# A four-layer transformer kernel: four row blocks moved from VectorE and four from ScalarE to GpSimd, and new orders at the attention's end and in the slice attention

### Which function is being tuned?

```python
h = tok(x)                                   # patches, layer norm
h = h + attn(layernorm(h))                   # "attention"
h = h + ffn(layernorm(h))                    # "FFN": attention over 64 learned slices
h = h + window_attn(layernorm(h))
h = h + moe(layernorm(h))

# attn: causal, with a second softmax on scores damped by distance
p_ = softmax(where(mask, scores, -1e32)) * mask
dist = sqrt(clip((p_.sum(-1) - cumsum(p_)) * abs(i - j), 0))
total_effect = clip(exp(dist * -softplus(gammas)), 1e-5, 1e5)
p = softmax(where(mask, scores * total_effect, -1e32))
out = (p @ v) @ out_w.T + out_b

# ffn
w = softmax((x @ W_x @ W_slice + b) / temp)      # tokens to 64 slices, per head
token = (w.T @ fx) / (w.sum(tokens) + 1e-5)
attn = softmax(token @ W_q @ (token @ W_k).T * scale)
out = (w @ (attn @ (token @ W_v))) @ W_out + b_out
```

### What was edited?

1. In the attention, GpSimd shifts blocks 8 to 15 in seven tensor_tensor instructions per sequence (rectangles and small pieces of the triangle); before, VectorE shifted blocks 8 to 11 and ScalarE shifted and exponentiated 12 to 15. All three thirds are now exponentiated by ScalarE at the copy out of PSUM. The upper part of S2 gets its fill value for all blocks from 8 on.
2. At the attention's end the last effects stand straight behind the last logarithms on ScalarE, the first portion of row statistics covers 4 sequences instead of 14, the zero transfers that VectorE waits for have a semaphore of their own, and the order of the last steps is changed on TensorE, ScalarE and VectorE.
3. In the FFN, TensorE transposes the weights behind the slice sums, ScalarE copies them behind the slice inverses and the exponentials, VectorE computes the slice means earlier, and `wT_sb` is waited for between the two halves of `mix`.

The diff, cut to its core:

```diff
--- before.py
+++ after.py
...
@@ -257,7 +257,7 @@
         def one_columns(pool):
             g = nc.gpsimd
             pool.wait_ge(zeroed, 80)
-            g.memset(S2[:, WIDE_OFF[HALF]:WIDE_OFF[LONG]], -NEG)
+            g.memset(S2[:, WIDE_OFF[HALF]:], -NEG)
             for u in range(2):
                 for kb in range(2):
                     at = kb * H * P
...
@@ -832,15 +832,6 @@
                     act.wait_ge(log_steps, b + 1)
                     a.activation(inv, inv, ACT.Exp, scale=-1.0).then_inc(inv_ready.sem, 1)
 
-                def shifted_exponentials(b, u):
-                    act.wait_ge(y_used.sem, y_used.done(b))
-                    act.wait_ge(t_ready.sem, t_ready.done(b, before=1))
-                    for j in range(LONG, NQ):
-                        at = OFF[j] // QB
-                        last = a.activation(S2[:, WIDE_OFF[j]:WIDE_OFF[j] + SPAN[j]], Z[:, OFF[j]:OFF[j] + SPAN[j]],
-                                            ACT.Exp, bias=top2[:, at:at + 1], scale=-1.0)
-                    last.then_inc(s2_ready.sem, 1)
-
                 def probabilities(b, u, thirds):
                     act.wait_ge(pv_ready.sem, pv_ready.done(b, before=2))
                     for c in thirds:
@@ -848,8 +839,7 @@
                         bank = 2 + 2 * ((3 * u + c) % 2)
                         thirds_of = PT[:, u].rearrange("p (k n) -> p k n", k=3 * HALF // 4)
                         mine = thirds_of[:, 0:2] if c == 0 else thirds_of[:, 1 + c:4 + c:2]
-                        a.activation(mine, psum[:, bank:bank + 2, :], ACT.Copy if c == 2 else ACT.Exp,
-                                     scale=1.0 if c == 2 else -1.0).then_inc(p_ready.sem, 1)
+                        a.activation(mine, psum[:, bank:bank + 2, :], ACT.Exp, scale=-1.0).then_inc(p_ready.sem, 1)
 
                 def step(b, u, there):
                     if there(0):
...
@@ -881,6 +870,29 @@
                 g.memset(logit_w[:], 0.0)
                 g.memset(mix_w[:], 0.0)
                 g.memset(vo_w[:], 0.0).then_inc(fold_zeroed, 1)
+                scores_of = Z[:].rearrange("p (n c) -> p n c", c=PAIR)[:, ::-1]
+                least_of = top2[:, 0::PAIR // QB][:, ::-1]
+                shifted_to = S2[:, WIDE_OFF[HALF]:].rearrange("p (n c) -> p n c", c=2 * P)
+
+                def shift(rows, columns):
+
+                    mine = slice(rows.start - HALF, rows.stop - HALF)
+                    keys = slice(columns.start * QB, columns.stop * QB)
+                    return g.tensor_tensor(shifted_to[:, mine, keys], scores_of[:, mine, keys],
+                                           bcast(least_of[:, mine, None], [P, len(rows), len(columns) * QB]), ALU.subtract)
+
+                def step(b, u, there):
+                    pool.wait_ge(y_used.sem, y_used.done(b))
+                    pool.wait_ge(t_ready.sem, t_ready.done(b, before=1))
+                    wait_apart(pool)
+                    shift(range(HALF, NQ), range(0, HALF + 1))
+                    for first, signal in ((HALF, s2_mid), (LONG, s2_ready)):
+                        if first == LONG:
+                            shift(range(first, NQ), range(HALF + 1, LONG + 1))
+                        shift(range(first + 1, first + 2), range(first + 1, first + 2))
+                        shift(range(first + 2, first + 4), range(first + 1, first + 3))
+                        shift(range(first + 3, first + 4), range(first + 3, first + 4)).then_inc(signal.sem, 1)
+                return step
 
             def vector(dve):
                 v = nc.vector
@@ -888,7 +900,6 @@
 
                 def masked_scores(b, u):
                     dve.wait_ge(e_ready.sem, e_ready.done(b, before=2))
-                    dve.wait_ge(y_used.sem, y_used.done(b, before=2))
                     for n, bank in enumerate(BANKS):
                         dve.wait_ge(s_ready.sem, s_ready.done(b, n))
                         wait_apart(dve)
@@ -918,7 +929,7 @@
 
                 def scaled_scores(b, u):
                     st = Steps(dve, shift_steps, 4, b)
-                    dve.wait_ge(s2_mid.sem, s2_mid.done(b, before=1))
+                    dve.wait_ge(s2_short.sem, s2_short.done(b, before=1))
                     dve.wait_ge(s2_ready.sem, s2_ready.done(b, before=1))
                     for n, part in enumerate(PARTS):
                         dve.wait_ge(te_ready.sem, te_ready.done(b, n))
@@ -943,10 +954,6 @@
 
                     for j in range(HALF):
                         shift(j).then_inc(s2_short.sem, 1) if j == HALF - 1 else shift(j)
-                    dve.wait_ge(t_ready.sem, t_ready.done(b, 1, before=1))
-                    for j in range(HALF, LONG):
-                        last = shift(j)
-                    last.then_inc(s2_mid.sem, 1)
 
                 def heads_outputs(b, u):
                     dve.wait_ge(inv_ready.sem, inv_ready.done(b))
...
@@ -1040,10 +1047,11 @@
             def sync(sp, done):
                 zeros = w("x_w", P)[D:P, 0:2 * ROWS]
                 sp.wait_ge(done.sem, done.done(B - 1))
-                for tile in (xT[D:P], VO[D:P], stT[D:P], mixT[D:P], aT[D:P]):
-                    flat = tile.rearrange("p u n -> p (u n)") if len(tile.shape) == 3 else tile.rearrange("p u h g -> p (u h g)")
+                sp.dma_start(xT[D:P].rearrange("p u n -> p (u n)"), zeros).then_inc(x_zeroed, 16)
+                for tile in (VO[D:P], stT[D:P], mixT[D:P], aT[D:P]):
+                    flat = tile.rearrange("p u h g -> p (u h g)")
                     for at in range(0, flat.shape[1], 2 * ROWS):
-                        sp.dma_start(flat[:, at:at + 2 * ROWS], zeros).then_inc(zeroed, 16)
+                        sp.dma_start(flat[:, at:at + 2 * ROWS], zeros).then_inc(ffn_zeroed, 16)
 
             def tensor(pe):
                 t_ = nc.tensor
@@ -1086,12 +1094,12 @@
                 def mix(b, u):
                     after(pe, "stT_sb", b)
                     after(pe, "stT_one", b)
-                    after(pe, "wT_sb", b)
                     wait_apart(pe)
                     for h in range(H):
                         last = t_.matmul(psum[0:D1, MIX_BANK, h * G:(h + 1) * G], mix_w[:, h], stT[:, u, h, :],
                                          start=True, stop=True)
                     last.then_inc(at["mix"].sem, 1)
+                    after(pe, "wT_sb", b)
                     for h in range(H):
                         last = t_.matmul(psum[0:G, VO_BANK, h * D:(h + 1) * D], stT[:, u, h, :], vo_w[:, h, :],
                                          start=True, stop=True)
@@ -1137,15 +1145,15 @@
                     if there(1):
                         logits(b + 1, 1 - u)
                     if there(0):
-                        transpose_weights(b, u)
+                        slices(b, u, 0)
                     if there(-1):
                         transpose_attention(b - 1, 1 - u)
                     if there(0):
-                        slices(b, u, 0)
+                        slices(b, u, 1)
                     if there(-1):
                         attended(b - 1, 1 - u)
                     if there(0):
-                        slices(b, u, 1)
+                        transpose_weights(b, u)
                     if there(-1):
                         rows_out(b - 1, 1 - u)
                     if there(2):
@@ -1169,15 +1177,6 @@
                         a.activation(aT[0:G, y].rearrange("p h g -> p (h g)"), psum[0:G, ROW_BANK, :],
                                      ACT.Copy).then_inc(at["aT_sb"].sem, 1)
                     if there(0):
-                        after(act, "wT", b)
-                        after(act, "rows", b, 2)
-                        a.activation(WT[:, u].rearrange("p h n -> p (h n)"),
-                                     psum[:, W_BANK:W_BANK + 2, :].rearrange("p k n -> p (k n)"),
-                                     ACT.Copy).then_inc(at["wT_sb"].sem, 1)
-                    if there(1):
-                        after(act, "shifted", b + 1)
-                        a.activation(Wn[:, x], Wn[:, x], ACT.Exp).then_inc(at["exped"].sem, 1)
-                    if there(0):
                         after(act, "slices", b)
                         after(act, "stT_sb", b, 2)
                         a.activation(slice_inv[:, u], psum[D:P, SLICE_BANK, :], ACT.Ln,
@@ -1188,6 +1187,15 @@
                         after(act, "scores", b, 2)
                         a.activation(stT[D:D1, u].rearrange("p h g -> p (h g)"), slice_inv[0:1, u], ACT.Identity,
                                      bias=1.0, scale=-1e-5).then_inc(at["stT_one"].sem, 1)
+                    if there(1):
+                        after(act, "shifted", b + 1)
+                        a.activation(Wn[:, x], Wn[:, x], ACT.Exp).then_inc(at["exped"].sem, 1)
+                    if there(0):
+                        after(act, "wT", b)
+                        after(act, "rows", b, 2)
```

(78 more changed lines are left out.)

### Where does the old version spend its time?

The page is one execution under the profiler, slowest core; times in us unless marked ns, Lnnn a source line. Parts: engine busy times, 40 slices in busy tenths (PEclk is TensorE's granted clock), DMA queues, the critical chain, the costliest instruction groups (busy, mean ns, idle before and its releaser), DMA issues.

```text
span 871.0 us, 17916 instructions
## 1 busy us (share of the span) xinstructions
PE 712.5 (82%) x5372; PEld 583.5 (67%) x5382; DVE 698.5 (80%) x2239; ACT 580.7 (67%) x1364; POOL 115.4 (13%) x115
## 2 busy tenths in 40 slices
PE   7999874776777777777767899999978999878997
PEld 5887663666666666666655677777665666667887
DVE  5777588889999999999975777777766888878885
ACT  2667566799999999999863555555544666635442
POOL 2122100000000000000003011111113555500000
PEclk8999965799998899999889999999998999969999
DMA  4315010010000000000021000000000000000001
GB/s 154 137 30 202 2 10 6 1 10 7 6 7 6 7 6 6 6 6 3 4 57 38 1 2 0 0 0 0 0 2 1 0 0 0 2 2 1 0 0 49
DMA packets 55671, 16.81 MB, mean 19 GB/s; under 512 B 51344, under 2 KB 53520, under 8 KB 54864
## 3 DMA queue, kind: packets, MB, share of 16 engines
q1 hardware_dynamic: 55632, 16.34, 8.0%
HBM read 6.89 MB, written 1.05 MB: 9 GB/s over the span
## 4 chain that ended last, share of the span: by engine, by line
DVE 38%; PE 25%; issue 14%; ACT 8%; POOL 2%; DVEq 1%; ACTq 0%; POOLq 0%
DVE Ex L907 8%; DVE S L898 4%; PE psum L709 3%; PE psum L737 3%; DVE S L941 3%; PE psum L1656 3%; DVE least L928 2%; DVE Z L925 2%; DVE Wn L1246 2%; DVE wtop L1245 2%; PE psum L1092 2%; PE psum L1381 2%; PE psum L1096 2%; DVE Hd L1784 2%; PE psum L1400 2%
## 5 line engine op out<-in xcount | busy, mean ns | idle before, releaser
L709 PE MATMUL psum<-QK,Qd 128*128 (+12 forms) x512 | 98.9, 350 | 33.6 <-DVE top L898 33.6
L709 PEld LDWEIGHTS psum<-QK,Qd 128*128 128x128 f32 x512 | 91.2, 228 | 46.0 <-DVE top L898 29.4
L737 PE MATMUL psum<-PT,Vm 128*128 128x128 f32 (+1 forms) x512 | 97.5, 348 | 10.6 <-issue 5.9
L1221 POOL TENSOR_TENSOR Wn<-Wn,winv 128x1024 f32<-128x1024 f32 x16 | 30.4, 1900 | 492.6 <-DVE winv L1256 492.6
L737 PEld LDWEIGHTS psum<-PT,Vm 128*128 128x128 f32 x512 | 80.8, 204 | 17.8 <-issue 9.1
L806 ACT ACTIVATE Ex<-S,top 128x256 f32<-128x256 f32 (+15 forms) x256 | 80.0, 396 | 16.6 <-DVE top L898 16.4
L816 ACT ACTIVATE Ex<-Ex,scale 128x256 f32<-128x256 f32 (+15 forms) x256 | 78.1, 399 | 11.5 <-DVE Ex L917 11.5
L898 DVE CUSTOM_DVE_ANT_0 S<-psum,causal 128x256 f32<-128x256 f32 (+15 forms) x256 | 61.3, 296 | 24.2 <-PE psum L709 17.2
L907 DVE TENSOR_TENSOR_SCAN Ex<-tables_sb,Ex 128x2176 f32<-128x2176 f32 x16 | 74.9, 4682 | 1.4 <-ACT Ex L806 1.4
L721 PE MATMUL psum<-W,S 128*128 128x128 f32 x384 | 56.8, 307 | 3.5 <-DVE S L941 2.3
L747 PE MATMUL psum<-out_wb,oT 128*128 128x64 f32 x64 | 11.9, 317 | 53.5 <-DVE oT L954 53.5
(11 more groups left out here) (276 smaller groups left out, 1720.3 us busy)
## 6 DMA issues: line engine op xcount, KB each, us to landing
tables_sb<-tables SPq DMA_DIRECT2D x1, 2176.0 KB, 8.2
chunks<-x_chunks SPq DMA_DIRECT2D x16, 128.5 KB, 2.1
Qd<-S SPq DMA_DIRECT2D x2, 1024.0 KB, 4.8
Vm<-S SPq DMA_DIRECT2D x2, 1024.0 KB, 4.6
Qd<-QK SPq DMA_DIRECT2D x128, 8.0 KB
W<-weights SPq DMA_DIRECT2D x1, 1842.0 KB, 12.5
Vm<-V SPq DMA_DIRECT2D x32, 32.0 KB, 2.3
out<-h_all SPq DMA_DIRECT2D x1, 768.0 KB, 4.7
```

What stands on the lines that cost most here:

```text
L709: last = t_.matmul(psum[:, (u * NB + n) % 2, at:at + SPAN[j]], Qd[:, u, j].rearrange("p h q -> p (h q)"), QK[:, bass.ds(b * ROWS, SPAN[j]) ...
L737: last = t_.matmul(psum[:, 6 + u, kb * P:ROWS], vm[kb], mine, start=(h == 0 and kb == 0), stop=(h == H - 1 and kb == 0), skip_group_check= ...
```

### How long did it take before?

| what | before |
|---|---|
| time, median of 3 runs | 873.25 us (869.32 to 873.32) |
| the profiled execution: its time, its span | 872.75 us, 871.0 us |
| busy share: PE, DVE, ACT, POOL | 82%, 80%, 67%, 13% |
| mean granted TensorE clock | 0.922 |
| 120 to 400 us (attention), 280 us: PE, DVE, ACT, POOL busy | 200.97, 257.47, 249.31, 0.00 us |
| 440 to 480 us (joint), 40 us | 28.72, 23.78, 18.53, 6.85 us |
| 480 to 600 us (FFN), 120 us | 112.48, 91.56, 70.00, 19.00 us |
| last effects (L821) start, last Z products (L925) start | 438.71 us, 445.22 us |
| last attention output added to h_all (L958) | 467.67 us |

### What did the forecast say?

The prediction took VectorE to be busy nearly all of the attention loop and TensorE to pace the FFN. Gains of 10 + 5 + 9 = 24 us from 873.25, shaded to 22, gave 851 us; range 838 to 864 us.

### What happened to the run time?

Run time went down by 2.6%.

The kernel after takes 849.62 us (median of 4 runs, 845.4 to 852.05) against 873.29 us for the kernel before (4 runs beside it). The ratio is 0.9738, 95% interval 0.9701 to 0.9775: 23.7 us less, where 22 were forecast.

The account below looks back on a forecast made before the run.

Parts of the forecast that it names:

- 10 + 5 + 9: Gains forecast for the attention loop, the attention's end and the FFN, in us, summing to 24 us.
- the joints between stages: Between stages: joints rarely pass every gain on, so the 24 us sum was shaded to 22 us.
- The move to GpSimd: Attention loop: VectorE sheds about 0.9 us a batch, but only 0.65 us counted, as the scan also waits for ScalarE's exponentials.
- forecast 4: Attention loop: GpSimd's 1,600 columns with small pieces should take 4 us, starting when the row minima are ready.
- The 20.36 us a sequence of the forecast: Attention loop: one batch takes 20.36 us from scan to scan, with VectorE busy nearly all of it.
- The loop's term of 10 us: Attention loop: 0.65 us saved for each of 15 batches, 10 us.
- The last scaling can start at about 440 instead of 445.22: Attention's end: earlier last effects, four batches of statistics and waiting for one transfer only bring its end 5 us forward.
- The FFN, 0.7 us for each of 13 sequences: FFN: slice sums ahead of weight transposes cover TensorE's waits of 0.49 and about 0.3 us; 9 us in all.
- The strongest counter-case: Attention loop: SBUF contention stretches GpSimd's shifts, masking grows over 1.5 us a batch; 880 us; chance of slower 0.04.

### Why was the prediction right in its total, and where it was not?

The kernel went from 873.29 to 849.62 us. The main cause is the attention loop: from its first to its last long scan it takes 294.5 us and not 309.2, and with the loop's part of the change alone in the kernel before it takes 294.7 us (861.9 us in all against 871.43). Second is the FFN with 12.6 us, of which 4.1 us are given back behind it. Of the loop's 14.7 us about 8.2 come from the work moved to GpSimd and 6.5 from one deleted wait of VectorE on its own last instruction. The 851 us forecast came from three terms, 10 + 5 + 9, less 2 for the joints between stages; in the profiles they are 14.7, 0 and 12.6, less 4.1. That the total came out right is luck: the loop gave 4.7 us more than forecast and the end 5 us less, and the 3.6 us more of the FFN and the 2.1 us more that are given back cancel in part too.

- **The move to GpSimd, counted at 0.65 us a sequence since the long scan also waits for ScalarE's exponentials: right.** VectorE lost 0.86 us of shifts (2.29 to 1.43), and the stretch from the masking to the scan shrank by 0.75 us (6.94 to 6.19). In the last sequence of the loop VectorE's shifts end at 406.01, ScalarE's exponentials at 406.05, and the scan starts at 406.09, so both bounds have met; four of the 16 scans show a wait for the exponentials, 2.8 us together. GpSimd takes 3.91 us for its eight instructions (eight, and not the seven that the change was said to have), forecast 4, and starts right behind the least values. With the move but the old wait the loop takes 300.9 us, 8.3 us less than before, against 10 forecast. The 20.36 us a sequence of the forecast are the last distance of two scans; the steady ones were 20.69 and 20.54, but no term of the sum uses it.
- **The loop's term of 10 us was too small, as one deleted line was not priced.** The masking waited for a semaphore that VectorE's own scan of least values sets, the instruction just ahead of it. The trace of the kernel before shows it as 0.38 us of idle time released by that scan. With that line alone taken out of the kernel before, the loop takes 302.6 us, 6.6 less, and the kernel 865.39 us, ratio 0.9927 (0.9896 to 0.9958); put back into the kernel after it makes the loop 6.4 us longer. So about 6.5 of the 14.7 us had no term in the forecast.
- **"The last scaling can start at about 440 instead of 445.22; the end of attention follows: 5 us": this step failed.** Counted from the last long scan, the last scaling starts at 24.7 us and not 26.4, 1.7 us earlier; and the end of attention does not follow it: 49.0 us against 48.9. Two errors lie in it. First, waiting for one transfer does not help when that transfer starts late: SyncE issues it at 425.27, right behind the value transfers of the last sequence (which stand ahead of it in SyncE's program and wait for TensorE's products of two sequences earlier, which end at 423.86), and VectorE, which arrives at 422.2, waits 5.67 us and not 2.27. Second, the shifts of the last sequence but one were moved behind this wait, and they feed TensorE: it stands idle for 6.02 us and then runs 16 transposes at a granted clock of 0.50. With those shifts put ahead of the statistics and of the wait, TensorE waits 0.72 us and the end takes 45.8 us, although the value products behind the transposes then run at a granted clock of 0.64 and not 1.00. With the new end alone in the kernel before, the end takes 50.3 us against 48.9, within what profiles differ by, and the time is 1.0049 (1.0018 to 1.008) of before; so the new order brings nothing, with GpSimd's shifts or without. The issue behind the value transfers is read from the trace; it was not tried with another order on SyncE.
- **The FFN, 0.7 us for each of 13 sequences as TensorE no longer waits for the slice means and the attended output: right for a sequence; for the whole stage 9 us was too small.** From one sequence to the next it is 10.19 us and not 10.90, and both waits of TensorE are gone (0.49 us before the mixing products, 0.33 us before a weight load of the row products). From the first FFN output to the last it takes 155.9 us and not 166.1, and 164.6 to 164.7 us in three other profiles with the old orders, 155.6 to 156.6 us with the new ones. Ahead of the first output another 2.4 us are gained. And with the FFN's orders alone the kernel takes 864.48 us, ratio 0.9912 (0.9876 to 0.9947).
- **The strongest counter-case, GpSimd and VectorE slowing each other in SBUF: real, but it costs nothing in the loop.** While GpSimd shifts, VectorE masks scores out of PSUM: 0.39 us for 224 columns beside GpSimd's long piece and 0.39 us without it, and a mean of 295 ns for all maskings against 296 ns before. Of VectorE's instructions beside GpSimd's pieces only its own shifts were seen to stretch, and in the loop they start after GpSimd has finished (at 404.59, with GpSimd done at 404.28). At the end the last group collides and takes 3.81 us and not 1.43, but there the chain runs over TensorE, which is busy with value products until 442.1.
- **2 us off, as the joints between stages rarely pass everything on: right in kind, too small.** Behind the last FFN output, where nothing was edited, the kernel after takes 217.7 us and not 213.6. Most of that is the joint to the next layer: 21.5 us and not 18.3, at a granted clock of 0.75 and not 0.93. The three profiles with all parts of the change have 21.4 to 21.5 us there, at 0.74 to 0.75; with the FFN's orders alone it is 18.7 us at 0.91. Why the clock falls there stays open. The stretch ahead of the loop differs by up to 8.3 us between the profiles, and TensorE's granted clock there differs with it.

### What carries over to other kernels?

Read the deleted waits of a diff as carefully as the moved work: an engine that waits for its own last instruction shows as a short idle time released by itself, and in a loop of 16 it was worth 6.5 us, four fifths of what the moved work brought. Before work is put behind a wait, ask which other engine that work feeds; an earlier arrival at a wait whose end does not move gains nothing, and all that stands behind it arrives late. Work for GpSimd beside a full VectorE is cheap where VectorE then runs instructions that do not collide with it: look at what runs side by side, not at the sums.

### What did the runs show of the hardware that was not expected?

VectorE's shift (tensor_scalar, float32 from SBUF to SBUF) does not share with GpSimd's tensor_tensor: it stands until GpSimd's instruction is over. In the kernel after, the last eight shifts and GpSimd's eight pieces beside them (ns: shortest, median, longest of one), and the longest of each in the timeline:

```profile
L952 DVE TENSOR_SCALAR S<-Z,top x8: 231/267/2122, 436.2 to 439.8; 128x16 f32<-128x16 f32 x1, 128x32 f32<-128x32 f32 x1, 128x48 f32<-128x48 f32 x1, 128x64 f32<-128x64 f32 x1
...
L881 POOL TENSOR_TENSOR S<-Z,top x8: 206/272/2180, 436.4 to 440.2; 128x16 f32<-128x16 f32 x4, 128x64 f32<-128x64 f32 x2, 128x1152 f32<-128x1152 f32 x1, 128x256 f32<-128x256 f32 x1
...
436.52 2.12 DVE L952 TENSOR_SCALAR S<-Z,top 128x48 f32<-128x48 f32 x1
...
436.41 2.18 POOL L881 TENSOR_TENSOR S<-Z,top 128x1152 f32<-128x1152 f32 x1 [12.72 <-DVE top L942]
```

One shift of 48 columns took 2,122 ns, from 436.52 to 438.64; GpSimd's piece of 1,152 columns ran from 436.41 to 438.59. The median shift took 267 ns. The Trainium skill, "SBUF — State Buffer", section "SBUF: two separate sides", says that VectorE in a 2-port mode and GpSimd take a shared pair of ports as an exclusive lock for the whole instruction, and that the loser blocks fully; this trace agrees, though it does not show the mode in which the shift ran. The masks, which read their scores from PSUM, were not stretched beside such a piece (0.39 us for 224 columns with and without it).

A wait of VectorE for its own previous instruction costs 0.46 us a time here (0.83 against 0.37 us from start to start, behind a scan of 0.44 us). The Trainium skill, "VectorE: DVE Perf Modes", section "The DRAIN you can't avoid", reports that eight chained copies took the same time with a semaphore after each as with one after the last; here, with the wait itself on the path, the kernels before with and without that one line differ by 6.6 us in the loop and the kernels after by 6.4, and the measurement decides.

TensorE's granted clock moved whole stretches that no edit touched. From 20 to 40 us it was 0.87 in the kernel after and 0.62 with the new end alone, and the first long scan came at 111.6 and 115.4 us. That is why stretches say more here than spans.
